# Attention and FFN kernel: context and Wk loaded and multiplied before x in the opening

### What does this kernel compute?

```python
def attn(query, kv):                      # query = layernorm(x), kv = context; 2048 tokens, width 512
    q = (query @ Wq + bq).reshape(B, L, 8, 4, 128)
    k_, v_ = jnp.split(kv @ Wkv + bkv, 2, axis=-1)       # 8 key and 8 value heads of 128
    scores = jnp.einsum('blkgd,bmkd->bkglm', q, k) / sqrt(128)     # within each block of 64 tokens
    o = jnp.einsum('bkglm,bmkd->blkgd', softmax(scores), v).reshape(B, L, 4096)
    return o @ Wo + bo

x = x + attn(layernorm(x), ctx)
x = x + jnp.einsum('bsh,oh->bso', layernorm(x), W * mask)
```

### What was edited?

The opening loads are issued in another order: the first context tile, Wk and the other three context tiles come first, the four tiles of x behind them, and Wq, the biases and Wv last as before. ACT splits context and Wk first, then takes the root for x, then splits the first half of Wq ahead of the turned x; it splits Wv behind the first key product. DVE makes the low parts of Wk and of the context before the statistics and the normalisation of x. TensorE runs 20 identity transposes in place of 40, and turns x behind the first key product in place of ahead of it. The number of bytes and of all other instructions is unchanged.

```diff
--- before.py
+++ after.py
@@ -236,12 +236,12 @@
 
             def load_first():
 
+                for k in range(KT):
+                    if k == 1:
+                        sp.dma_start(wk_stage, wk_heads[0]).then_inc(wk_loaded, 16)
+                    sp.dma_start(ctx_staged(0, k), ctx_tiles[k, 0]).then_inc(ctx0_loaded[k], 16)
                 for j in range(NT):
                     sp.dma_start(x_stage[:, j, :], x_groups[0, :, j, :]).then_inc(x0_loaded[j], 16)
-                for k in range(KT):
-                    if k == 2:
-                        sp.dma_start(wk_stage, wk_heads[0]).then_inc(wk_loaded, 16)
-                    sp.dma_start(ctx_staged(0, k), ctx_tiles[k, 0]).then_inc(ctx0_loaded[k], 16)
                 sp.dma_start(wq_stage[:, :, 0:2 * HD], wq_heads[0, :, :, 0:2 * HD]).then_inc(q01_loaded, 16)
                 sp.dma_start(wq_stage[:, :, 2 * HD:], wq_heads[0, :, :, 2 * HD:]).then_inc(wq_loaded, 16)
                 sp.dma_start(bias_stage[:, :], bqkv[0]).then_inc(bias_loaded, 16)
@@ -623,16 +623,16 @@
             act.wait_ge(root_set, 1)
             nc.scalar.activation(root[:, :], root[:, :], ACT.Sqrt).then_inc(root_left, 1)
             act.wait_ge(root_left, 1)
+            ctx_hi_parts(0, (0,))
+            wk_hi_part(0)
+            ctx_hi_parts(0, (1, 2, 3))
             roots(0)
-            ctx_hi_parts(0, (0, 1))
-            wk_hi_part(0)
-            ctx_hi_parts(0, (2, 3))
+            q01_hi_part(0)
             xT_hi_parts(0)
-            q01_hi_part(0)
             q23_hi_part(0)
             bias_part(0)
+            k_hi_part(0, 0, 0)
             wv_hi_part(0)
-            k_hi_part(0, 0, 0)
             q_hi_part(0, 0)
             q_hi_part(0, 1)
             ctx_hi_parts(1, (0, 1))
@@ -900,8 +900,6 @@
 
             nc.vector.memset(square[:, :], 0.0).then_inc(y_left, NT)
             nc.vector.memset(root[:, :], 1.0).then_inc(root_set, 1)
-            norm_stats(0)
-            normed(0)
             dve.wait_ge(wk_hi_done, 1)
             nc.vector.tensor_tensor(wk_lo[:, :, :], wk_stage, f32(wk_hi[:, :, :]),
                                     ALU.subtract).then_inc(wk_ready, 1)
@@ -909,6 +907,8 @@
                 dve.wait_ge(ctx_hi_done, k + 1)
                 nc.vector.tensor_tensor(cT_lo[:, k, 0:GT], ctx_staged(0, k), f32(cT_hi[:, k, 0:GT]),
                                         ALU.subtract).then_inc(ctx_ready, 1)
+            norm_stats(0)
+            normed(0)
             xT_lo_parts(0, (0, 1))
             dve.wait_ge(q01_hi_done, 1)
             nc.vector.tensor_tensor(wq_lo[:, :, 0:HD], wq_stage[:, :, 0:HD], f32(wq_hi[:, :, 0:HD]),
@@ -1154,11 +1154,11 @@
                              for k in range(KT)]).then_inc(f_mm, 1)
 
             pe.wait_ge(ident_ready, 1)
-            for _ in range(40):
+            for _ in range(20):
                 nc.tensor.transpose(bank(5)[:, 0:P], ident[:, :], ident[:, :])
-            turn_x(0)
             pe.wait_ge(wk_hi_done, 1)
             proj_first_k()
+            turn_x(0)
             proj_first_q()
             pe.wait_ge(q01_ready, 1)
             proj_q(0, 1)
```

### Where does the old version spend its time?

The page is one execution under the profiler, slowest core; times in us unless marked ns, Lnnn a source line. Parts: engine busy times, 40 slices in busy tenths (PEclk is TensorE's granted clock), DMA queues, the critical chain, the costliest instruction groups (busy, mean ns, idle before and its releaser), DMA issues.

```text
span 1068.8 us, 15857 instructions
## 1 busy us (share of the span) xinstructions
PE 1062.7 (99%) x5876; PEld 903.7 (85%) x5876; DVE 785.8 (74%) x1356; ACT 535.6 (50%) x1036; POOL 239.2 (22%) x195
## 2 busy tenths in 40 slices
PE   8999999999999999999999999999999999999999
PEld 7888888888888888888888888888888888888887
DVE  7877766777666767877967776577776676787994
ACT  5744545355453645546654553546354364555520
POOL 2440504023040502215152130404012050401200
DMA  6530302012020211012441020202102030110222
GB/s 227 178 118 1 109 1 59 29 36 72 7 82 0 69 39 49 21 65 84 178 167 41 30 79 1 88 0 69 39 11 78 0 108 0 51 50 1 79 99 99
DMA packets 45831, 67.17 MB, mean 63 GB/s; under 512 B 4064, under 2 KB 18144, under 8 KB 45792
## 3 DMA queue, kind: packets, MB, share of 16 engines
q1 hardware_dynamic: 45792, 66.64, 18.7%
HBM read 60.34 MB, written 6.29 MB: 62 GB/s over the span
## 4 chain that ended last, share of the span: by engine, by line
PE 98%; DMA 1%; ACT 0%; SPq 0%; issue 0%; DVE 0%
PE ps L961 86%; PE ps L1033 6%; PE ps L1044 5%; PE ps L972 1%; DMA wo_stage<-ctxT 1%; ACT xT_hi L436 0%; SPq L240 0%; SPq L244 0%; PE ps L1007 0%; PE ps L1001 0%; PE ps L1004 0%; ACT wq_hi L436 0%; ACT cT_hi L436 0%; SPq L243 0%; DVE acc L898 0%
## 5 line engine op out<-in xcount | busy, mean ns | idle before, releaser
L341 POOL TENSOR_TENSOR wo_lo<-wo_stage,wo_hi 128x512 fp32r<-128x512 f32 x64 | 80.8, 1295 | 606.7 <-ACT wo_hi L436 606.7
L961 PE MATMUL ps<-xT_hi,wq_hi 128*128 128x512 f32 x508 | 201.3, 396 | 0.0
L961 PE MATMUL ps<-wo_hi,o_hi 128*128 128x512 f32 x512 | 200.3, 391 | 0.0
L961 PE MATMUL ps<-wo_lo,o_hi 128*128 128x512 f32 x512 | 199.6, 390 | 0.0
L961 PE MATMUL ps<-wo_hi,o_lo 128*128 128x512 f32 x512 | 199.3, 389 | 0.0
L961 PE MATMUL ps<-xT_lo,wq_hi 128*128 128x512 f32 x508 | 198.0, 390 | 0.0
L961 PE MATMUL ps<-xT_hi,wq_lo 128*128 128x512 f32 x508 | 197.6, 389 | 0.0
L672 DVE SCALAR_TENSOR_TENSOR q_lo<-ps,bias_now,q_hi 128x512 fp32r<-128x512 f32 x128 | 92.8, 748 | 88.9 <-ACT q_hi L436 88.9
L748 DVE TENSOR_TENSOR scoresT<-ps,scoresT 64x512 f32<-64x512 f32 x128 | 88.0, 688 | 88.4 <-ACT scoresT L436 85.9
L436 ACT ACTIVATE q_hi<-ps,bias_now 128x512 fp32r<-128x512 f32 x128 | 85.0, 691 | 89.3 <-PE ps L961 86.7
L961 PEld LDWEIGHTS ps<-xT_hi,wq_hi 128*128 128x128 f32 x508 | 95.3, 188 | 23.2
(11 more groups left out here) (112 smaller groups left out, 2011.2 us busy)
## 6 DMA issues: line engine op xcount, KB each, us to landing
wo_stage<-wo SPq DMA_DIRECT2D x16, 1024.0 KB, 5.4
wq_stage<-wq SPq DMA_DIRECT2D x15, 1024.0 KB, 5.5
scoresT<-wkv SPq DMA_DIRECT2D x16, 256.0 KB, 2.8
probs<-wkv SPq DMA_DIRECT2D x8, 512.0 KB, 3.4
acc<-x SPq DMA_DIRECT2D x4, 1024.0 KB, 6.1
x_stage<-x SPq DMA_DIRECT2D x3, 1024.0 KB, 6.6
wo_stage<-ctxT SPq DMA_DIRECT2D x8, 256.0 KB, 5.4
ctx_stage<-ctxT SPq DMA_DIRECT2D x8, 256.0 KB, 4.0
```

Source lines behind the costliest of these rows:

```text
L341: return nc.gpsimd.tensor_tensor(lo, stage, f32(hi), ALU.subtract)
L961: mm = nc.tensor.matmul(o, a, b, start=(3 * n + i == 0), stop=(3 * n + i == last))
```

### What were the times without the change?

| | |
|---|---|
| median of 3 executions | 1070.37 us (1070.26 to 1070.89) |
| profiled execution, its own time | 1070.56 us |
| profiled execution, span | 1068.8 us |
| TensorE (PE) busy | 1062.7 us, 99% of the span |
| DVE, ACT, POOL busy | 785.8, 535.6, 239.2 us |
| granted TensorE clock, mean | 1.00 |
| chain that ended last | PE 98%, DMA 1% |
| the 40 identity transposes | 6.85 us from 1.54 us |
| load of x group 1 | issued at 12.24 us |

### Faster or slower?

The edit hardly moved the run time (+0.41%).

With the change the kernel takes 1074.73 us (median of 7 runs, 1072.61 to 1076.73), against 1070.37 us before (7 runs, 1069.89 to 1070.89): the ratio is 1.0041, 95% interval 1.0032 to 1.0050. It is slower, and its runs lie over a range of 4.1 us where those of the kernel before lie within 1.0 us.

| run of the changed kernel, us | 1072.61 | 1073.42 | 1074.51 | 1074.73 | 1075.77 | 1075.81 | 1076.73 |
|---|---|---|---|---|---|---|---|
| mean granted clock | 0.998 | 0.998 | 0.995 | 0.995 | 0.995 | 0.995 | 0.994 |

The account below looks back on a forecast made before the run. It took the way of the data to TensorE to bound the opening, PE running nearly without a gap afterwards. 1070.37 us plus 2.8 (including the first 1.9) and part of up to 1 us gave 1073.3, range 1072.1 to 1074.8.

Parts of the forecast that it names:

- the first term: Opening: with x loaded behind the context, TensorE's dense work starts at about 20.6 us, some 1.9 us later.
- the 0.9 us set down for a late load: Opening: x group 1 lands at about 23 us, so the first scores shift 2.8 us, including the dense start's 1.9.
- x is complete at about 11.6 us, the turn starts at about 14.9.: Opening: last x tile in at 11.6 us, its statistics until 12.3, transposes from about 14.9 in place of 10.18.
- The key product moves off the path, and the dense start is 1.9 us later.: Opening: the key product's 3 us run in the wait for x; dense work still starts some 1.9 us later.
- The late load of x group 1 brings the shift to 2.8 us.: Opening: group 1's load, issued near 16.9 us, lands at about 23; scores start near 31.3 in place of 28.5.
- The gap may leave PE slow, up to 1 us.: Opening: PE's gap from about 9.5 to 14.9 us may leave its transposes slow, adding up to 1 us.

### Why was the prediction right or wrong?

It forecast 1073.3 us, slower, with a range of 1072.1 to 1074.8; the kernel came out at 1074.73, at the upper edge. The direction and the first term were right, one term cost nothing, and one was mis-sized. That the sum came within the range owes something to luck: the 0.9 us set down for a late load stood in for part of what the clock cost.

**The main cause.** In the opening PE's dense stretch begins when x has been normalised, turned, split and multiplied, and the change puts x behind the context. With PE kept busy by identity transposes that serve nothing else, 40 at the start and 24 behind the key product, so that the granted clock stays at 1.00, the changed order takes 1072.14 us where the kernel before, run beside it, takes 1070.12: 2.0 us are the order. Left as the change has it, PE has nothing to do for 3.2 us ahead of the turn of x, the granted clock falls to 0.50 there, and the median is 1074.73 against 1070.37, which is 4.36 us: the other 2.3 are the clock. With 20 at the start and 28 behind the key product, the six runs in which the clock held lay 1.5 us above the kernel before, which would leave 2.8 to the clock. In the profiled execution the turn took 3.67 us in place of 2.02 and the first q product 5.22 in place of 3.55, and of the 2.98 that it took with dummy work and a full clock.

**"x is complete at about 11.6 us, the turn starts at about 14.9."** It started at 14.30, and x was in earlier than said: its last tile was issued at about 4.6 us and no tile took more than 6.2 us to land, so at about 10.8. The step from the end of x's statistics to the first transpose was 14.30 less 11.80, 2.5 us, as read from the kernel before (2.56). What set the statistics was another thing than the step said: they ran from 9.34 without a pause, so DVE waited for no tile of x, and the chain of waits of the changed kernel goes through the context:

```profile
2.68 5.37 DMA wo_stage<-ctxT
...
8.07 0.64 ACT cT_hi L436
...
8.73 0.69 DVE cT_lo L908
9.42 2.39 DVE stats L688 x4
```

The last context tile, its high part and its low part stand ahead of x's statistics on DVE. So the start of the turn came close for another reason than the one given. In two other executions of the new order the last context tile landed at 8.58 and 8.82 us in place of 8.05, and the turn began at 14.85 and 15.08.

**"The key product moves off the path, and the dense start is 1.9 us later."** The product did run in the wait, if in pieces, each as its context tile came, and ended at 11.09 (the prediction had PE's gap begin at 9.5). With the clock held, the dense start was 2.19 us later in the profiled execution and the time 1.5 to 2.0 us longer in the medians. This term was right, for the reason given: x was turned 4 to 5 us later, and the 3 us of key product did not pay for that.

**"The late load of x group 1 brings the shift to 2.8 us."** The load of the next 512 tokens of x waits for the turn, and the step held that their statistics, and with them the first scores, would come later for it. It cost nothing. The load was issued late, at 18.01 us in place of 12.24, but it landed in 5.3 us, at about 23.3, and DVE came to its statistics only at 25.39, right behind the low part of the first q product. From the dense start to the first scores passed 9.94 us before, 9.95 after the change, and 9.91 with the clock held, and PE was busy in all of it. The step had two things wrong. It took the 8.27 us from the statistics to the last low part of q as a chain of DVE work that the scores wait for. But DVE idled ahead of that low part, 0.30 us in the kernel before and 0.31 in the changed one, until ACT had the high part; and ACT had waited for PE's own q product, which stands ahead of the scores anyway. In the changed kernel:

```profile
32.21 0.69 ACT L436 ACTIVATE q_hi<-ps,bias_now 128x512 fp32r<-128x512 f32 x1 [1.00 <-PE ps L961]
```

And it started this stretch at the landing, without asking when DVE would be free in the new schedule: the work in front of the statistics had moved by as much. With the clock held this was close, a landing at about 22.3 us with DVE free at 22.39; whether a later one would have cost something, no run shows.

**"The gap may leave PE slow, up to 1 us."** The mechanism was right and the size was not: 2.3 us or more in the medians, and 3.8 in the profiled execution, whose turn began 0.78 us earlier than with the clock held and whose dense work began 3.01 later. The estimate of 1 us is what 16 transposes lose at 171 in place of 105 ns; it has nothing for the work behind them, and the turn alone lost 1.65. The clock came back 9 us after PE had restarted (14.30 to about 23.6), so the 12 long matmuls of the first q product were paid at half clock as well, 5.22 us where they took 2.98 with the clock held. The term was also put down as a possible extra, while the mean clock was below 1.00 in all 7 runs. The Trainium skill, TensorE: Matmul & The Clock Gate, section What's actually happening, says that the clock is granted by how busy the PE has lately been, judged in windows that run on freely and don't begin with the kernel. The runs are in keeping with this as far as they go, for the same program comes out differently from run to run: the changed kernel had mean clocks from 0.994 to 0.998 and times from 1072.61 to 1076.73 us, and with 28 dummy transposes added behind the key product it held the clock in 6 of 11 runs (1071.93 to 1072.11) and lost it in 5 (1073.01 to 1075.29).

**Was it the number of identity transposes?** The change also cuts them from 40 to 20. Put back to 40 in the new order, the time was 1074.71 us (ratio to before 1.0035, 1.0023 to 1.0046), so the cut is not what made it slow. The count may bear on how surely the clock holds once the gap is filled: it held in 11 of 11 runs with 40 at the start and 24 in the gap, and in 6 of 11 with 20 and 28. Cut to 20 in the old order, the clock fell in 9 of 11 runs, but the time was only 1071.54 (ratio 1.0008, 0.9999 to 1.0017). The fall was cheaper there for two reasons that the traces show and no run separates. The clock was low for some 7 us and not 10, so that the first q product ran at full clock; and with the key product between the turn and the q product, the parts of x and Wq were ready when PE came to them, which gave back 0.8 us.

**What stays open.** How much of the 2.0 us is the order of the loads, and how much the order of DVE's work, was not tried: with x's statistics ahead of the context's low parts the turn might start a little sooner.

### What carries over to other kernels?

When an opening has two input chains, this case speaks for loading first the one with more steps between its landing and the matmul (here statistics, root, normalisation, turn and split, against a mere split), and letting the short chain's product run while the long one's parts are made. A reorder that hides matmul work in a wait can make the wait behind it longer: look at what PE does just ahead of the critical work, and read the clock column there, since dummy work at the start and in the gap gave back at least 2.3 us here. A transfer that starts later need cost nothing if it lands before its consumer is free, so compare its landing with the new schedule of the consumer, not with the old one, and ask what the work behind it really waits for.

### What did the runs show of the hardware?

The return of the clock took longer than the fall, and neither took a fixed time. In the changed kernel it fell about 2.2 us after the last matmul and came back about 9 us after the restart. In the old order with 20 identity transposes it fell about 3 us after the last one (5.74 to about 8.7) and came back about 5 us after the restart (10.47 to about 15.5). In the new order with 28 dummy transposes behind the key product it fell at about 8.5, 0.7 us after a matmul, with PE working only in pieces since 5.64, and came back about 3 us after the key product's dense stretch began (8.7 to about 11.9). PE's gap of 1.8 us in the kernel before left the clock at a mean of 1.00 in 35 of the 38 runs of it beside the experiments.

The clock column does not tell of the first microseconds. In the changed kernel 12 identity transposes ran in the 2 us from 2 to 4, at a column of 1.00, where 19 ran in the 2 us from 6 to 8 of the kernel before, at the same 1.00. The changed kernel:

```profile
2.00:4.00 2.00, 2.00 (x12) 2.00 (x11) 0.00 (x0) 0.23 (x2) 0.00 (x0) 1.00 0.56 178
```

The rate of equal instructions shows what the column doesn't.
